# Queries rotated three steps ahead, and the side work of the query steps placed by a table

### What is the reference?

```python
xn = layernorm(x)
# attention: 16 heads of 128 + 64 (rotary), latent key/value of 64
q = (rms_norm(xn @ w_q_a, g_q_a) @ w_q_b)          # heads of 192: q_nope 128, q_pe 64
kv = rms_norm((xn @ w_kv_a)[..., :64], g_kv_a) @ w_kv_b
q_pe, k_pe = apply_rotary(q_pe), apply_rotary(k_pe)
attn = softmax(causal(q_full @ k_full.T / sqrt(192))) @ v @ w_o
# experts: 64 experts, the best 8 of each token, 64 slots per expert, first come first served
topk_w, topk_idx = top_k(softmax(xn @ router_w.T), 8); topk_w /= topk_w.sum()
moe = sum over chosen e with a slot: topk_w * (silu(xn @ w_gate[e]) * (xn @ w_up[e])) @ w_down[e]
return x + attn + moe
```

### What was edited?

In the query steps VectorE rotates three steps ahead (`rotate(i + 3)`, was `i + 2`), and the f16 subtraction `q_low(i - 1)` stands behind the side work of its step, no longer ahead of it. The 18 top-eight operations lie on the steps of a table, `TOP_STEPS`; before, a formula spread them evenly over steps 8 to 46. The other side work (variances, scales, latent rows and keys of the last batch, expert shares) moves to other steps on all engines, and `expert_shares` has four parts instead of three. ScalarE takes the last batch's square root at step 1, was 4. In the router stage, normalisation, its root and the casts of the rotary weights move by one or two blocks.

```diff
@@ -65,6 +65,9 @@
 
 
 HEADS_BEFORE = [0, 0, 1, 2, 3, 4, 5, 6, 8, 9, 10, 11, 12, 13, 15, NH, NH]
+
+
+TOP_STEPS = [9, 11, 13, 14, 16, 17, 23, 25, 26, 28, 29, 31, 33, 36, 39, 41, 44, 47]
 
 
 def heads_at(j):
@@ -534,12 +537,12 @@
             for i in range(4 * NB):
                 if i == 4:
                     token_keys(1)
-                if i in (6, 8, 10, 12):
-                    key_rope(3, i // 2 - 3)
-                if i in (14, 16):
-                    key_low(2, i // 2 - 7)
+                if i in (8, 11, 14, 17):
+                    key_rope(3, i // 3 - 2)
                 if i in (20, 22):
-                    key_low(3, i // 2 - 10)
+                    key_low(2, i // 2 - 10)
+                if i in (28, 29):
+                    key_low(3, i - 28)
                 if i == 4 * NB - 1:
                     pool.wait_ge(s_rowsd, 48)
                     fetch(0, 0)
@@ -668,8 +671,8 @@
 
             for j in range(NB):
                 g = j // 4 - 1
-                if j in (4, 8):
-                    root(j // 4 + 1)
+                if j in (3, 7):
+                    root(j // 4 + 2)
                 if j in (2, 6, 10):
                     xt_out(j // 4 + 1)
                 first_out(j)
@@ -686,8 +689,8 @@
                     qa_high(2 * j - 11 - 4 * g)
                 if j in (9, 13):
                     keys_high(j // 4 - 2)
-                if j in (5, 7):
-                    rope_high(j // 6)
+                if j in (6, 9):
+                    rope_high(j // 8)
 
 
             def four_heads(g, m):
@@ -720,23 +723,23 @@
             def queries():
                 for i in range(4 * NB):
                     b, m = place(i)
+                    if i == 6:
+                        keys_by_expert()
                     if i + 2 < 4 * NB:
                         four_heads(i + 2, (i + 2) % 16)
-                    if i == 4:
+                    if i == 1:
                         scale_root(3)
-                    if i == 6:
-                        keys_by_expert()
                     if i == 10:
                         keys_high(2)
                     if 2 <= i < 18:
                         shares_exp(i - 2)
-                    if i in (9, 11, 13, 15):
-                        qa_high(i // 2 + 8)
-                    if i == 17:
+                    if i in (13, 16, 19, 21):
+                        qa_high((13, 16, 19, 21).index(i) + 12)
+                    if 22 <= i < 30:
+                        shares_out(2 * i - 44)
+                        shares_out(2 * i - 43)
+                    if i == 24:
                         keys_high(3)
-                    if 21 <= i < 29:
-                        shares_out(2 * i - 42)
-                        shares_out(2 * i - 41)
                     if i == 4 * NB - 1:
 
                         act.wait_ge(s_proj, 4 * NB)
@@ -956,8 +959,6 @@
                 for hd in heads_at(j):
                     if hd > 0:
                         heads_low(hd - 1)
-                if j in (4, 8):
-                    normalise(j // 4 + 1)
                 router_max(j)
                 if j == 14:
                     heads_low(NH - 1)
@@ -972,21 +973,21 @@
                     qa_low(2 * j - 11 - 4 * g)
                 if j == 11:
                     chosen(0)
-                if j in (7, 9):
-                    rope_low(j // 8)
+                if j in (3, 7):
+                    normalise(j // 4 + 2)
+                if j in (9, 11):
+                    rope_low(j // 10)
 
             def expert_shares(step):
-                if step == 0:
+                if step < 2:
                     dve.wait_ge(s_selk, 2)
                     dve.wait_ge(s_ex, NB)
-                    for n in range(2):
-                        ex = EX[:, 8 * n:8 * n + 8, :]
-                        ins = dve.scalar_tensor_tensor(out=ex, in0=SELK[:, :, n, :], scalar=1.0, in1=ex, op0=ALU.min,
-                                                       op1=ALU.mult)
-                    link(ins)
-                if step == 1:
+                    ex = EX[:, 8 * step:8 * step + 8, :]
+                    link(dve.scalar_tensor_tensor(out=ex, in0=SELK[:, :, step, :], scalar=1.0, in1=ex, op0=ALU.min,
+                                                  op1=ALU.mult))
+                if step == 2:
                     link(dve.tensor_reduce(den[:, 1, :], EX, AX.X, ALU.add))
-                if step == 2:
+                if step == 3:
                     link(dve.scalar_tensor_tensor(out=den[:, 1, :], in0=den[:, 0, :], scalar=1e-20, in1=den[:, 1, :],
                                                   op0=ALU.mult, op1=ALU.add))
                     dve.reciprocal(den[:, 2, :], den[:, 1, :]).then_inc(s_den, 1)
@@ -1051,31 +1052,31 @@
                 for i in range(4 * NB):
                     b, m = place(i)
                     k, last = i // 16, i >= 3 * 16
-                    if i + 2 < 4 * NB:
-                        rotate(i + 2, (i + 2) % 16)
+                    if i + 3 < 4 * NB:
+                        rotate(i + 3, (i + 3) % 16)
                     if i == 4 * NB - 1:
                         row_max(0)
-                    if i > 0:
-                        q_low(i - 1, *place(i - 1))
                     if i == 0:
-                        without_best(3)
+                        variances(3)
                         below_max(0)
                         below_max(1)
                     if i == 1:
+                        without_best(3)
+                    if i == 2:
                         chosen(1)
-                    if i == 3:
-                        variances(3)
-                    if i == 5:
+                    if i == 4:
                         scales(3)
-                    if i in (12, 14, 16, 18):
-                        qa_low(i // 2 + 6)
-                    if 18 <= i < 21:
+                    if i in (18, 19, 20, 21):
                         expert_shares(i - 18)
-                    if i == 8:
+                    if i in (15, 18, 24, 27):
+                        qa_low((15, 18, 24, 27).index(i) + 12)
+                    if i == 9:
                         dve.wait_ge(s_key, 2)
-                    n = (i - 8) * 18 // 39
-                    if 8 <= i < 47 and n != (i - 9) * 18 // 39:
+                    if i in TOP_STEPS:
+                        n = TOP_STEPS.index(i)
                         first_of_halves(n // 2, n % 2)
+                    if i > 0:
+                        q_low(i - 1, *place(i - 1))
                     if last and m < 8:
                         first_of_all(m)
                     if last and m == 11:
@@ -1141,6 +1142,7 @@
                 dve.wait_ge(s_qad[g], 80)
             rotate(0, 0)
             rotate(1, 1)
+            rotate(2, 2)
             queries()
 
             recip(0)
```

### What did one profiled run look like?

The page is one execution under the profiler, slowest core; times in us unless marked ns, Lnnn a source line. Parts: engine busy times, 40 slices in busy tenths (PEclk is TensorE's granted clock), DMA queues, the critical chain, the costliest instruction groups (busy, mean ns, idle before and its releaser), DMA issues.

```text
span 574.5 us, 12282 instructions
## 1 busy us (share of the span) xinstructions
PE 518.1 (90%) x4010; PEld 352.4 (61%) x4010; DVE 415.6 (72%) x1141; ACT 361.8 (63%) x1122; POOL 332.0 (58%) x480
## 2 busy tenths in 40 slices
PE   2988985977999879999999999999999999999995
PEld 1554543534455556677666677657676666777884
DVE  5485775898999777777878887878878888773111
ACT  2574777858666666777667777767776777772000
POOL 0110356868889834666655667555676555763654
PEclk9998998999999999999999999999999999999998
DMA  8993520020400131452423434343433325322774
GB/s 243 263 376 115 118 55 20 9 58 8 120 2 0 3 106 34 106 113 74 112 73 70 109 77 111 74 91 90 90 100 91 90 75 103 84 32 30 229 213 137
DMA packets 76540, 56.11 MB, mean 98 GB/s; under 512 B 28864, under 2 KB 74816, under 8 KB 76352
## 3 DMA queue, kind: packets, MB, share of 16 engines
q1 hardware_dynamic: 69328, 45.51, 28.5%
q0 software_dynamic: 6144, 9.44, 9.7%
q10 hardware_dynamic: 1008, 0.39, 0.3%
HBM read 38.82 MB, written 13.34 MB: 91 GB/s over the span
## 4 chain that ended last, share of the span: by engine, by line
PE 52%; DVE 17%; issue 11%; POOL 8%; ACT 6%; DMA 4%; SPq 1%; POOLq 0%; DVEq 0%; ACTq 0%
PE psum L1346 13%; PE psum L1357 10%; PE psum L1325 5%; PE psum L1327 5%; PE psum L1326 5%; PE psum L1377 4%; DVE small L1094 3%; PE psum L1216 3%; POOL work L513 2%; DMA queries<-in_L_attn_w_kv_b_dram 2%; ACT queries L702 2%; POOL work L569 2%; DVE work L1003 2%; POOL work L571 2%; PE psum L1387 2%
## 5 line engine op out<-in xcount | busy, mean ns | idle before, releaser
L513 POOL TENSOR_SCALAR work<-work,small 128x32 f32<-128x32 f32 (+15 forms) x224 | 111.0, 504 | 113.3 <-DVE small L1100 113.0
L765 ACT ACTIVATE work<-psum,small 128x512 f32<-128x512 f32 (+3 forms) x256 | 131.9, 525 | 11.7 <-DVE small L1094 10.6
L1094 DVE TENSOR_REDUCE small<-psum 128x2 f32<-128x832 f32 (+15 forms) x128 | 92.4, 722 | 36.0 <-PE psum L1329 33.6
L1346 PE MATMUL psum<-constants,work 128*128 128x128 f32 x640 | 96.3, 280 | 5.0 <-POOL work L513 3.7
L1346 PEld LDWEIGHTS psum<-constants,work 128*128 128x128 f32 x640 | 69.3, 141 | 33.2 <-issue 16.4
L1357 PE MATMUL psum<-work,values 128*64 128x256 f32 x640 | 80.8, 381 | 2.5 <-DVE work L1111 1.9
L1285 PE MATMUL psum<-work 128*128 128x512 f16 x320 | 80.0, 382 | 1.2 <-ACT queries L611 1.2
L773 ACT ACTIVATE work<-psum 128x512 f32<-128x512 f32 (+3 forms) x128 | 56.0, 437 | 35.3 <-PE psum L1346 35.0
L1111 DVE COPY work<-psum 128x512 f32<-128x512 f32 (+3 forms) x128 | 62.1, 485 | 17.3 <-PE psum L1346 15.1
L1325 PE MATMUL psum<-keys_t,queries 128*128 128x448 f16 (+15 forms) x256 | 69.9, 279 | 1.4 <-DVE queries L1011 1.4
L1327 PE MATMUL psum<-keys_t,queries 128*128 128x448 f16 (+15 forms) x256 | 69.9, 279 | 0.0
(11 more groups left out here) (142 smaller groups left out, 938.9 us busy)
## 6 DMA issues: line engine op xcount, KB each, us to landing
work<-in_L_ffn_w_gate_dram SPq DMA_DIRECT2D x32, 192.0 KB, 2.9
work<-in_L_ffn_w_up_dram SPq DMA_DIRECT2D x32, 192.0 KB, 3.5
work<-in_L_ffn_w_down_dram SPq DMA_DIRECT2D x32, 192.0 KB, 3.8
moe_sums<-queries SPq DMA_DIRECT2D x1, 4224.0 KB, 19.4
work<-moe_sums SPq DMA_DIRECT2D x32, 128.0 KB, 2.5
queries<-in_L_attn_h_dram SPq DMA_DIRECT2D x4, 512.0 KB, 12.0
queries<-in_L_attn_w_o_dram SPq DMA_DIRECT2D x2, 1024.0 KB, 17.2
token_rows<-work SPq DMA_DIRECT2D x1, 2048.0 KB, 8.0
```

Of the source, the lines that this page charges most:

```text
L513: pool.tensor_scalar(x, x, rinv[:, g % 4, s:s + 1], 1.0, ALU.mult, ALU.mult).then_inc(s_nrm[s], 1)
L765: ins = act.activation(PR[g % 4][:, s, 0:n], bank[:, 2 * (g % 2) + s, 0:n], ACT.Exp, bias=nmax[:, g % 4, s:s + 1], accum_out=sums[:, g % 4 ...
L1094: dve.tensor_reduce(nmax[:, g % 4, :], bank[:, x:x + 2, 0:keys(t)], AX.X, ALU.max, negate=True)\
L1346: ins = pe.transpose(bank[:, 4 + s, k * P:(k + 1) * P], PR[g % 4][:, s, k * P:(k + 1) * P], ident)
```

### How fast was the old version?

| | |
|---|---|
| time, median of 3 runs | 575.14 us (573.17 to 576.68) |
| the profiled execution's own time | 576.25 us |
| its span in the trace | 574.5 us |
| mean granted TensorE clock | 0.988 |
| PE busy | 518.1 us (90%) |
| DVE busy | 415.6 us (72%) |
| ACT busy | 361.8 us (63%) |
| POOL busy | 332.0 us (58%) |

### Faster or slower?

The edit saved 2.6% of the run time.

| | before | after |
|---|---|---|
| time, median | 575.33 us (4 runs) | 560.48 us (4 runs, 558.72 to 562.13) |
| the profiled execution's own time | 576.25 us | 558.72 us |
| its span | 574.5 us | 556.9 us |
| mean granted TensorE clock | 0.988 | 0.998 |

The kernel is 14.85 us faster: ratio 0.9737, 95% interval 0.9696 to 0.9779. The forecast was 566.5 us with a range of 560.5 to 572. The four runs after the change are two of 558.7 and 558.9 us at a mean granted clock of 0.998 and two of 562.1 us at 0.992, and the profiled execution is the first of them, so the two pairs lie on either side of the range's lower end.

What follows compares the result with a forecast made beforehand. The prediction took the 64 query steps as a ring of engines, none full, with VectorE's 80.6 us of work in the first 48 as floor. 575.1 - 8 - 1.5 + 1 = 566.6 us; predicted 566.5, range 560.5 to 572.

Steps and rivals of the forecast that it cites:

- a ring of engines of which none is full: First 48 query steps, 97.3 us: VectorE busy 80.6 us, GpSimd 76.7, TensorE 80.6, each waiting for others in turn.
- VectorE at about 91%, 89 us: 8 us saved.: First 48 query steps: from 97.3 us to 89 us, over a floor of 80.6 us of VectorE work.
- About 2.6 us are the two table loads.: Query steps: of the 8 us saved, about 2.6 come from two 1.28 us loads around the late square root going.
- With three steps of lead and the subtraction last.: Query steps: the loop closes over three steps instead of two, and top-eight operations hide VectorE's 18.9 us wait for ScalarE's cast.
- Where no top-eight runs, subtractions start 1.53 us apart.: Query steps: spacing of VectorE's subtractions at 181.07 and 182.60 us, read as steps free of top-eight operations.
- The tail, 1.5 us for one step less behind the wait for the slot rows.: End of the query steps: one step less remains after the slot rows arrive, saving about 1.5 us.
- The charge of 1 us for step 32: Query step 32: ScalarE waits for the last keys and the shares' store, which come later; 1 us lost.
- The router's moves I count as nothing.: Router stage, ahead of the query steps: its moved operations were given no gain or loss.
- The other side, 577 us.: Steps 28 to 34 queue up, ScalarE stands some 5 us, steps 13 to 30 return remaining gain; slower given 0.04.

### Why the forecast had the direction and missed the size

The forecast was 566.5 us, with 560.5 to 572 as the range, and 560.48 us was measured: a gain of 14.85 us where 8.6 were forecast. The mechanism was the one that was forecast; its size was not.

**The main cause.** The kernel is 14.85 us faster because VectorE no longer stands in a loop of engines that closes every two query steps; rotating one step further ahead is enough for nearly all of it. With that edit alone the kernel took 563.38 against 575.83 us, ratio 0.9794 (0.9752 to 0.9837); with the subtraction moved behind the side work as well 563.05 us, 0.9767 (0.9743 to 0.9791). The moves in the router stage alone gave 0.9975, 1.4 us. If the last two add, which was not tried, 2.33% and 0.25% are 2.6%, and the whole change has 2.63% (2.21 to 3.04). Nothing is left that the table or the other new places can be shown to add once the loop is open, though these intervals leave room for 2 or 3 us.

The lead is not the only way to part of this gain. The new kernel with the old lead and the old order took 568.19 us, 7.7 us more than with them, but still 8.5 us less than before (0.9853, 0.9825 to 0.9881). There the new places ease the closed loop: the router stage's moves are worth 1.4 us alone and the earlier square root 3.5 us alone; about 3.6 us of the 8.5 stay open.

**What bounds the stage.** The forecast said that the query steps are a ring of engines of which none is full. That was right. In the old order a cast on ScalarE released the subtraction, behind it stood a top-eight of about 1.2 us, behind that the rotation, which released ScalarE's copy, behind which stood the cast two steps later. One turn of this loop in the trace before, on VectorE and ScalarE (L1003 is the rotation, L697 the copy, L702 the cast, L1011 the subtraction):

```profile
159.91 0.41 DVE L1003 TENSOR_TENSOR work<-psum,constants 128x256 f32<-128x256 f32 x1
...
160.36 0.60 ACT L697 ACTIVATE work<-psum 128x512 f32<-128x512 f32 x1 [1.23 <-DVE work L1003]
...
160.85 0.59 ACT L702 ACTIVATE queries<-psum 128x512 f16<-128x512 f32 x1
...
161.48 0.69 DVE L1011 TENSOR_TENSOR queries<-psum,queries 128x512 f16<-128x512 f32 x1 [0.22 <-ACT queries L702]
...
162.15 1.20 DVE L1021 MAX8 eight_keys<-queries 128x8 f32<-128x1024 f32 x1
...
163.28 0.39 DVE L1003 TENSOR_TENSOR work<-psum,constants 128x256 f32<-128x256 f32 x1
```

From rotation to rotation these are 3.37 us for two steps, and the steps can't go faster than half of that. After the change two steps with one MAX8 took 3.05 us (rotations at 145.69 and 148.74), with no wait on VectorE. By the order of the code one step more of lead spreads the same loop over three steps, and then the engine with the most work sets the pace: VectorE is busy 60.57 of 60.80 us between 100 and 160.8 us, where before it was busy 68.38 of 75.80. TensorE is nearly as busy in part of this stretch (20.00 of 20.00 us from 140 to 160), but from 100 to 160 us it waits 4.6 us for GpSimd and ScalarE 13.2 us for the rotation, while VectorE waits for no one.

**"VectorE at about 91%, 89 us: 8 us saved."** This is the step that failed, by size. VectorE was busy 80.6 us of the first 48 steps, and I allowed nine per cent of idling, 8.4 us, for the coupling of four engines. The steps took 86.3 us, with VectorE busy for 82.6, or 96%, and idle for 3.7: 11.0 us saved, or 9.9 counted from the first rotation to the first of the final eight top-eights, which counts the rotation that moved ahead of the steps. Before the change, with the ring closed, VectorE was already at 90% from 100 to 176 us; so 91% as the figure for an open ring took nearly the old state of that stretch for the new one, and left gain only in the steps before it. In the two traces the idle time fell in both: from 9.3 to 3.5 us up to 100 us, and from 7.4 to 0.2 us behind it.

**"About 2.6 us are the two table loads."** The two loads around the late square root went, but no part of the gain can be given to them. With the square root and the variances that it reads moved alone, in the old loop, the kernel was 3.5 us faster (ratio 0.9909 to 0.9971). With the lead alone, and all three loads still in the trace, the stage from the first rotation to the first of the final top-eights took 89.7 us, against 89.8 after the whole change. So the loads seem to hide once ScalarE has a step of slack; the root was not moved alone in the open loop. The Trainium skill, in "ScalarE: Activation LUTs", section "What ACT_TABLE_LOAD costs", gives about 1283 ns for the load itself; the trace agrees, with 1.28 us for each. It also gives about 1380 ns of draining with each; the trace of before has load, root, load and exponential from 88.33 to 91.14 us without such a gap, and here the measurement decides: 1.28 us for each load.

**"With three steps of lead and the subtraction last."** I took the two as one remedy. They are two: the lead alone gave 11.9 us, the subtraction behind the side work alone, with the old lead, 8.1 us (568.05 us), and both 13.4 us. The order helps by another way: the top-eight then runs while the cast is awaited, and off the loop. VectorE's wait for the cast was still 9.0 us there, against 2.3 us with the lead and 18.9 us before. They do not add up, as behind both is the same floor, VectorE's work; whether the order adds anything to the lead is within the noise (medians of 563.38 and 563.05 us).

**"Where no top-eight runs, subtractions start 1.53 us apart."** This reading was wrong, and the sum does not use it. Between the subtractions at 181.07 and 182.60 us stand a MAX8 and a MATCH_REPLACE8 of the final search, 0.28 us each. A step without any took 0.93 us after the change (subtractions at 140.41 and 141.34).

**The tail, 1.5 us for one step less behind the wait for the slot rows.** Right, with 2.1 us measured. One rotation less stands behind that wait, so that one step less has to pass GpSimd after it. The three kernels with the lead need 24.4 us from the first final top-eight to the last subtraction; the five without need 26.2 to 26.6 us.

**The charge of 1 us for step 32, where the last keys and the shares' store come later.** ScalarE waits 0.56 us there for the store, and the stage is as long as with the lead alone, whose store and keys are at the old places (89.8 and 89.7 us). The charge was not due.

**"The router's moves I count as nothing."** Missed. Alone they gave 1.4 us (0.4 to 2.5; the kernel took 574.44 us). TensorE had waited 2.0 us for the last normalised rows there, and now doesn't. That is as large as the tail that I did count.

**The other side, 577 us.** A pile of transposes and stores before step 32 that holds ScalarE for some 5 us and gives the gain back did not occur, beyond the 0.56 us.

So the sum was 566.6 us from 8 us, 1.5 us and a charge of 1 us; the runs put 9.9 us, 2.1 us, 1.4 us and no charge in their place, 13.4 us, which lies within the interval of the gain (12.7 to 17.5 us). The first two of these come from one pair of traces and the third from times. The last 1.5 us can't be given to a term: the four executions of the new kernel alone differ by 3.4 us, from 558.72 us at a mean granted clock of 0.998 to 562.13 us at 0.992.

### What carries over to other kernels?

Where several engines form a ring through in-order queues, write down after how many steps the ring closes and what stands in it. One step more of lead can be worth up to the whole distance to the busiest engine's work. Here 96% of that engine was reached, so start the forecast from its work and not from a share that the closed ring already shows. Work that belongs to no ring, such as a long search, goes behind the operation that releases others and ahead of the one that waits. Two remedies for one wait do not add, and a cost read off a closed ring (a table load) may be worth nothing once the ring is open: test each alone.

### What did the runs show of the hardware?

VectorE can be kept full over a long mixed stretch. With the lead alone it was busy 20.00 of 20.00 us from 140 to 160 us, in 45 instructions, with no wait in that window. Starts can lie closer than durations: a subtraction of 0.67 us at 181.07 is followed by the next instruction at 181.67, after 0.60 us, in the trace before.

TensorE's granted clock fell in the router stage: 0.83 as the mean from 40 to 60 us before, a mix of its two levels of 1.2 and 2.4 GHz, and 1.00 after. The engine had stood 1.61 us for VectorE at about 40 us, and the four router matmuls then took 2.81 us instead of 1.56:

```profile
41.53 1.04 PE L1249 MATMUL psum<-queries,keys_t 128*64 128x256 f32 x2 [1.61 <-DVE w_values_out L923]
42.50 2.81 PE L1216 MATMUL psum<-queries 128*128 128x384 f32 x4
...
46.63 1.56 PE L1216 MATMUL psum<-queries 128*128 128x384 f32 x4
```

The Trainium skill, "TensorE: Matmul & The Clock Gate", Part 1, says that the clock goes to the lower level when the engine has been idle; these rows fit it, with the slow matmuls right behind the wait. But the length of this one wait does not decide it. With the router's moves alone TensorE waited only 0.57 us at this place, and the four matmuls at 41.11 still took 2.58 us; after the whole change it waited 0.57 us too, and they took 1.56. With the router's moves alone the mean of this stretch was 0.91, and with the lead alone, whose router stage is that of before, 0.83. The start of the query steps also varies between traces of kernels that are the same up to there: 74.5, 76.3, 76.5, 77.2 and 77.4 us. A shift of 2 to 3 us at that place in a single pair of traces is therefore no measurement.
